# Row sums of the attention's first norm and unit rows formed by ScalarE's accumulator

## The edit

The mean, the variance and the squared length of the unit rows are formed by ScalarE. Before, VectorE took statistics of each 128x128 tile (`bn_stats`, `bn_aggr`), and summed squares that ScalarE had written with one 128x1024 Square. Now ScalarE passes over each tile with Copy and the accumulator's output (sum), with Square and the negated mean as bias (variance), and, after weight and bias, with Square (length). The copy's and the squares' outputs are written to a buffer and not read. VectorE makes the negated mean of the sums, the product of it and the inverse root, and the bound of the length. The third pass begins at step 21, where the one Square stood at step 22.

```diff
-                        if a is not None and j == A_AT + 4:
-                            rstd(S1, "A", a, 1, eps_a, 1)
+                        if a is not None and A_AT - 2 <= j < A_AT + 2:
+                            act.wait_ge(sems["x_loaded"], raised("x_loaded", a, 16))
+                            for t in range(2 * (j - A_AT + 2), 2 * (j - A_AT + 2) + 2):
+                                ins = s.activation(SQA[:, t, :], X[:, t, :], ACT.Copy, accum_out=S1["w1"][:, t:t + 1])
+                            if j == A_AT + 1:
+                                ins.then_inc(sems["sumX_done"], 1)
+                        if a is not None and j in (A_AT + 3, A_AT + 4):
+                            act.wait_ge(sems["meanX_done"], raised("meanX_done", a, 1))
+                            for t in range(TPC * (j - A_AT - 3), TPC * (j - A_AT - 2)):
+                                ins = s.activation(SQA[:, t, :], X[:, t, :], ACT.Square, bias=S1["nmr"][:, t:t + 1],
+                                                   accum_out=S1["w2"][:, t:t + 1])
+                            if j == A_AT + 4:
+                                ins.then_inc(sems["varX_done"], 1)
+                                act.wait_ge(sems["varX_done"], raised("varX_done", a, 1))
+                                inv_root(S1["rstd"][:, :], S1["lnv"][:, :], S1["w2"][:, :], 1.0 / H, eps_a[:, 0:1], 0.0,
+                                         "aA", a, 1).then_inc(sems["rstdA_done"], 1)
...
-                        if a is not None and j == A_AT + 15:
+                        if a is not None and j in (A_AT + 14, A_AT + 15):
                             act.wait_ge(sems["xln_done"], raised("xln_done", a, 1))
-                            s.activation(SQA, XL[:, :, :], ACT.Square).then_inc(sems["sqA_done"], 1)
+                            for t in range(TPC * (j - A_AT - 14), TPC * (j - A_AT - 13)):
+                                ins = s.activation(SQA[:, t, :], XL[:, t, :], ACT.Square, accum_out=ms[:, t:t + 1])
+                            if j == A_AT + 15:
+                                ins.then_inc(sems["sqA_done"], 1)
...
             def minus_mean(small, block_name, b):
 
                 dve.wait_ge(sems[f"rstd{block_name}_done"], raised(f"rstd{block_name}_done", b, 1))
-                v.scalar_tensor_tensor(out=small["nmr"][:, :], in0=small["mv"][:, :, 0], scalar=-1.0,
-                                       in1=small["rstd"][:, :], op0=ALU.mult, op1=ALU.mult)\
-                    .then_inc(sems[f"nmr{block_name}_done"], 1)
+                if block_name == "A":
+                    ins = v.tensor_tensor(out=small["nmr"][:, :], in0=small["nmr"][:, :], in1=small["rstd"][:, :],
+                                          op=ALU.mult)
...
             def a_norm(a, n):
 
-                if n < 4:
-                    dve.wait_ge(sems["x_loaded"], raised("x_loaded", a, 16))
-                    norm_in(S1, X, "A", a, range(2 * n, 2 * n + 2))
+                if n == 2:
+                    dve.wait_ge(sems["sumX_done"], raised("sumX_done", a, 1))
+                    v.tensor_scalar(S1["nmr"][:, :], S1["w1"][:, :], -1.0 / H, None, ALU.mult)\
+                        .then_inc(sems["meanX_done"], 1)
                 elif n == 5:
+                    dve.wait_ge(sems["meanX_done"], raised("meanX_done", a, 1))
                     minus_mean(S1, "A", a)
                 elif n == 16:
                     dve.wait_ge(sems["sqA_done"], raised("sqA_done", a, 1))
-                    step(v.tensor_reduce(ms[:, :], SQA, AX, ALU.add), "vA", a)
                     v.tensor_scalar(n2[:, :], ms[:, :], 1e-24, None, ALU.max).then_inc(sems["n2_done"], 1)
```

More of the change, by code:

```diff
@@ L228, in build_layer_stack @@
             ("x_loaded", 16), ("out_stored", 16),
-            ("vA", 7), ("vB", 22), ("vC", 12), ("vD", 16), ("vN", 1),
+            ("vA", 5), ("vB", 22), ("vC", 12), ("vD", 16), ("vN", 1),
             ("aA", 8), ("aB", 1), ("aC", 3), ("aD", 1),
-            ("mvA_done", 2), ("mvB_done", 1), ("mvC_done", 1), ("mvD_done", 1),
-            ("rstdA_done", 2), ("rstdB_done", 1), ("rstdC_done", 1), ("rstdD_done", 1),
+            ("mvA_done", 1), ("mvB_done", 1), ("mvC_done", 1), ("mvD_done", 1),
+            ("rstdA_done", 2), ("sumX_done", 1), ("meanX_done", 1), ("varX_done", 1), ("rstdB_done", 1), ("rstdC_done", 1), ("rstdD_done", 1),
             ("x1_done", 1), ("x2_done", 1), ("x3_done", 1), ("x3_centred", 1), ("x4_done", 1),
@@ L685, in _, with rstd @@
             s.activation(knT[:, :], PS[:, 6, :], ACT.Copy).then_inc(setup_a, 1)
-            def rstd(small, block_name, b, k, eps, step_k):
+            def rstd(small, block_name, b, k, eps, step_k, out_k=1):
                 act.wait_ge(sems[f"mv{block_name}_done"], raised(f"mv{block_name}_done", b, k))
@@ L840, in part @@
                 elif what == "a_out":
-                    rstd(S1, "A", b, 2, eps_l, 8)
+                    rstd(S1, "A", b, 1, eps_l, 8, 2)
                 elif what == "b_turn":
@@ L1049, in minus_mean @@
                 dve.wait_ge(sems[f"rstd{block_name}_done"], raised(f"rstd{block_name}_done", b, 1))
-                v.scalar_tensor_tensor(out=small["nmr"][:, :], in0=small["mv"][:, :, 0], scalar=-1.0,
-                                       in1=small["rstd"][:, :], op0=ALU.mult, op1=ALU.mult)\
-                    .then_inc(sems[f"nmr{block_name}_done"], 1)
+                if block_name == "A":
+                    ins = v.tensor_tensor(out=small["nmr"][:, :], in0=small["nmr"][:, :], in1=small["rstd"][:, :],
+                                          op=ALU.mult)
+                else:
+                    ins = v.scalar_tensor_tensor(out=small["nmr"][:, :], in0=small["mv"][:, :, 0], scalar=-1.0,
+                                                 in1=small["rstd"][:, :], op0=ALU.mult, op1=ALU.mult)
+                ins.then_inc(sems[f"nmr{block_name}_done"], 1)
             def d_out(d, n):
```

## The computation

```python
mu = jnp.mean(x, axis=-1, keepdims=True)
var = jnp.mean(jnp.square(x - mu), axis=-1, keepdims=True)
x = (x - mu) * jax.lax.rsqrt(var + LN_EPS) * ln_weight + ln_bias
Q = _l2_normalize(x)                       # x / max(sqrt(sum(x*x)), 1e-12)
s = clip(Q @ K.T, -1 + 1e-6, 1 - 1e-6)     # K: 512 unit rows
X = _l2_normalize((1 - arccos(s) / pi) ** 9 @ q_weight) + bias
```

## Where the time went without the edit

| | |
|---|---|
| median of 3 runs | 1665.66 us (1662.32 to 1666.2) |
| profiled execution | 1668.04 us, span 1666.3 us |
| TensorE matmul busy | 1277.2 us (77%) |
| VectorE (DVE) busy | 1303.2 us (78%) |
| ScalarE (ACT) busy | 1016.5 us (61%) |
| GpSimd (POOL) busy | 777.7 us (47%) |
| mean granted TensorE clock | 0.867 |

### Profiler output for the unedited kernel

One profiled execution on the slowest core, in us unless ns is written; L12 is line 12 of the kernel. 1 busy time (PEld: TensorE's weight loads), 2 busy tenths in 40 slices (PEclk: granted clock), 3 DMA queues, 4 the chain that ended last, 5 costly groups with the idle time before them and its releaser, 6 DMA issues.

```text
span 1666.3 us, 16085 instructions
## 1 busy us (share of the span) xinstructions
PE 1277.2 (77%) x5036; PEld 668.3 (40%) x5036; DVE 1303.2 (78%) x2428; ACT 1016.5 (61%) x1360; POOL 777.7 (47%) x476
## 2 busy tenths in 40 slices
PE   3289589858988888898888888888888886865633
PEld 1233343335325622482247423652257224641223
DVE  2533869996998799979998899979997996339821
ACT  3525766685667757686668666775767562464312
POOL 2001036823683458626663659165844573343311
PEclk9679779987999889997999799979998897877756
DMA  8000000001000100010000100010001000100001
GB/s 211 13 0 1 0 13 1 0 1 38 0 1 1 49 2 26 1 39 12 26 1 21 30 0 26 1 50 1 26 1 36 3 26 0 50 26 13 13 25 38
DMA packets 53334, 34.13 MB, mean 20 GB/s; under 512 B 7145, under 2 KB 50072, under 8 KB 53248
## 3 DMA queue, kind: packets, MB, share of 16 engines
q1 hardware_dynamic: 49152, 25.05, 5.3%
q0 software_dynamic: 4096, 8.05, 1.7%
HBM read 20.32 MB, written 13.11 MB: 20 GB/s over the span
## 4 chain that ended last, share of the span: by engine, by line
PE 38%; issue 26%; DVE 24%; ACT 6%; POOL 3%; DMA 1%; DVEq 0%; SPq 0%; POOLq 0%; ACTq 0%
PE PS L1323 7%; DVE wide L1034 5%; PE PS L1344 5%; PE PS L1468 3%; PE PS L1513 3%; PE PS L1500 3%; DVE bst L943 3%; PE PS L1391 3%; PE PS L1314 3%; DVE hidden L1104 2%; DVE wide L1163 2%; PE PS L1571 2%; PE PS L1353 2%; PE PS L1558 2%; PE PS L1519 1%
## 5 line engine op out<-in xcount | busy, mean ns | idle before, releaser
L1034 DVE TENSOR_TENSOR_SCAN wide<-wide,PS 128x1024 f32<-128x1024 f32 x256 | 583.8, 2280 | 46.6 <-PE PS L1353 39.0
L587 POOL TENSOR_TENSOR XS<-XS,wide 128x1024 f32<-128x1024 f32 x242 | 483.1, 1996 | 229.8 <-DVE clear_of L1045 222.2
L1323 PE MATMUL PS<-XT,w1b_s 128*128 128x512 f32 x512 | 311.1, 693 | 10.9 <-ACT hidden L766 10.9
L724 ACT ACTIVATE wide<-DT,nega 128x1024 f32<-128x1024 f32 x256 | 290.6, 1140 | 31.8 <-DVE wide L1034 29.2
L1344 PE MATMUL PS<-hidden,w2b_s 128*128 128x512 f32 x512 | 271.2, 612 | 10.1 <-DVE hidden L1104 9.8
L766 ACT ACTIVATE hidden<-PS,b_s 128x512 f32<-128x512 f32 x256 | 174.3, 682 | 156.7 <-DVE hidden L1104 91.3
L1104 DVE TENSOR_TENSOR hidden<-hidden,PS 128x512 f32<-128x512 f32 x256 | 168.2, 665 | 46.0 <-PE PS L1331 43.9
L1344 PEld LDWEIGHTS PS<-hidden,w2b_s 128*128 128x128 f32 x512 | 95.6, 193 | 132.6 <-issue 109.5
L1353 PE MATMUL PS<-bs3T,sel_bs 48*128 48x512 bf16 x512 | 109.8, 432 | 49.2 <-DVE wide L1034 47.3
L1323 PEld LDWEIGHTS PS<-XT,w1b_s 128*128 128x128 f32 x512 | 85.5, 203 | 88.2 <-issue 72.9
L629 POOL TENSOR_TENSOR DT<-DT,hidden 128x1024 f32<-128x1024 f32 x16 | 37.5, 2342 | 175.0 <-DVE bs L1254 155.7
(11 more groups left out here) (197 smaller groups left out, 2171.7 us busy)
## 6 DMA issues: line engine op xcount, KB each, us to landing
X<-_attn_hidden_states_dram SPq DMA_DIRECT2D x8, 512.0 KB, 4.1
XD<-slot_x SPq DMA_DIRECT2D x8, 512.0 KB, 4.9
slot_y<-Y SPq DMA_DIRECT2D x8, 512.0 KB, 3.2
out_dram<-Y SPq DMA_DIRECT2D x7, 512.0 KB, 3.5
w1d_s<-in_L_ffn_W_dram SPq DMA_DIRECT2D x1, 2048.0 KB
w2d_s<-in_L_ffn_W_dram SPq DMA_DIRECT2D x8, 256.0 KB
w1b_s<-in_L_ffn_W_dram SPq DMA_DIRECT2D x1, 1024.0 KB
w2b_s<-in_L_ffn_W_dram SPq DMA_DIRECT2D x8, 128.0 KB
```

The costliest lines, as they stand in the source:

```text
L587: g.tensor_tensor(out=YX[:, d, :], in0=YX[:, d, :], in1=HS[:, k % N_H, :], op=ALU.add)\
L724: s.activation(dA[:, k % N_A, :], DT[:, d, :], ACT.Exp, scale=nega[:, d, n_:n_ + 1])\
L1034: v.tensor_tensor_scan(HS[:, k % N_H, :], dA[:, k % N_A, :], flat(PS[:, bank:bank + 2, :]), 0.0, ALU.mult, ALU.add)\
L1323: m.matmul(PS[:, Z0 + j % 2, :], w1b_s[:, e, f * P:(f + 1) * P], XT1[:, h * CH:(h + 1) * CH], start=True, stop=True).then_inc(sems["z_ps_d ...
```

## Measured

Slower: a run takes 1.2% more time than it did.

| | before | after |
|---|---|---|
| median | 1663.99 us (4 runs, 1660.78 to 1666.2) | 1683.19 us (4 runs, 1682.33 to 1683.75) |
| profiled execution | 1668.04 us, span 1666.3 us | 1682.84 us, span 1681.0 us |
| ratio | | 1.0121, 95% interval 1.0103 to 1.0139 |

The kernel became 19 us slower. The two profiled spans differ by 14.7 us only, as the profiled execution of before was one of its longer ones; so the traces can account for 14.7 us.

A forecast was written before the change was run, and what follows sets the result against it. VectorE was taken to set the pace where a new row's norm runs beside scans. Six rows at 4.5 - 3.2 us gain 8 us, the first row loses about 3, net 5: 1661 us, range 1648 to 1675.

The forecast's parts named there:

- a new idle time of 3.2 us a turn on VectorE, charged for that early wait: ScalarE's wait for GpSimd's second affine pass moves ahead of the next Relu, giving 3.2 us new VectorE idle a row.
- 4.5 us a row leave VectorE: Per row, eight statistics, eight aggregates and one reduction leave VectorE, less one new tiny operation: about 4.5 us.
- about 3.3 us of it should be kept in the early steps: The 16 mean and variance slices stand where ScalarE is half idle, so about 3.3 us should be kept.
- a slice takes 0.45 us, near 10 us a row on ScalarE: 24 slices of 128x128 replace one Square on ScalarE, estimated at 0.45 us each, near 10 us a row.
- the first row loses 3 us: The first row has nothing beside it; ScalarE's slices cost more than VectorE's operations, about 3 us lost, partly hidden.
- The rival named in the forecast: Accumulator reads make slices 0.6 us or more, Relus held back, late stall over 5 us, near 1674 us; slower 0.23.

The follow-up runs named there:

- the early part alone: The changed kernel with the one Square at step 22 and VectorE's `tensor_reduce` put back, so only mean and variance on ScalarE: 1673.02 us, ratio 1.0047.
- the early slices without the relief: The kernel before with the 16 early slices and accumulator reads added on ScalarE, results unused, VectorE's statistics kept: 1668.4 us against 1661.36, ratio 1.0046.
- the relief without the slices: The kernel before without VectorE's eight statistics and eight aggregates of the attention's first norm, two memsets instead: 1661.11 us against 1661.36, ratio 0.9988.

## Review

### Why the prediction was wrong

**The outcome and its cause.** The forecast was 1661 us (1648 to 1675) and a small gain as the likeliest case; the kernel took 1683.19 us against 1663.99. The main cause is where ScalarE waits for GpSimd. ScalarE's stream is in order, and the change makes it wait for the norm's second affine pass at step 21 of the loop, ahead of a Relu that TensorE and VectorE need, where it had waited at step 22. With that one wait moved a step earlier in the kernel before, and nothing else, the kernel took 1680.38 us against 1664.67 (1.0096); with the changed kernel's last eight slices, and what follows them, moved a step later, it took 1661.51 us. The third pass alone, put into the kernel before, took 1684.49 us, as much as the whole change. The forecast saw this stall, and charged 3.2 us a row for it. It failed in the gain that was to outweigh the stall: 4.5 us a row were counted as won, and with the early part alone in place the turns stayed at 177.5 us.

**Step: a new idle time of 3.2 us a turn on VectorE, charged for that early wait.** Nearly right. In the changed kernel VectorE stood idle 2.85 us for the Relu in each of six turns, and 0.83 us more in most of them for a decay that the next four slices pushed back: (17.1 + 4.4) / 6 = 3.6 us a turn. The last 12 scans of a turn took 37.9 us there, and 34.4 us with the last pass one step later, so the stall cost 3.5 us; against 35.1 us before, 2.8 us are left. TensorE, idle 4.26 us, ran some 7 us at 1.2 GHz behind the stall. Over all six turns these scans grew by 16.2 us, and the first row began 2.8 us later: together 19.0 us, an estimate close to the 19.2 us between the medians, in which nothing of the early gain is left.

**Step: 4.5 us a row leave VectorE.** Too large. VectorE's busy time fell by 24.1 us over 8 rows, 3.0 us a row. The means of one instruction (0.278 us for the statistics, 0.152 us for the aggregates) were multiplied by counts, though such instructions overlap when they follow each other: before the change 128 statistics were busy for 28.0 us together and 320 aggregates for 25.5 us, so 0.219 and 0.080 us each. And the new small operation took 0.51 us where 0.16 us had been put. In the Trainium skill, "Perfetto Trace Analysis", section "Optimizing Scalar/DVE Operations", an operation of VectorE on SBUF has an overhead of about 60 ns, and the profiled latency holds it about twice, as the half for the write acknowledgement overlaps the next instruction. The trace agrees for the statistics: 0.278 less 0.219 us is 59 ns.

**Step: about 3.3 us of it should be kept in the early steps.** This step failed. The early steps did become shorter, by 2.2 us a turn, but the turn did not. In the kernel with VectorE's statistics left out and only two memsets in their place, the median was 1661.11 us against 1661.36, and the last three distances between turns were 177.5 us, exactly as before. In it TensorE's clock was still 0.61 of full speed in a window at the start of the turn in which it had been 0.99, and of the 2.2 us gained, 1.3 us were lost in the first scans and 0.9 us between the loops. The kernel before has one turn with the same 0.61, and there the same scans took 12.8 us in place of 11.5 us, with no instruction changed. So for the first scans the clock and the lost time go together; for the 0.9 us between the loops it is argued only, and no run set the clock by itself. The forecast looked for the limit only in the stage that gets shorter, and took VectorE's full busy share there (12.00 of 12 us) as proof that its time was the kernel's time.

**Step: a slice takes 0.45 us, near 10 us a row on ScalarE.** Each has two instructions of 0.30 (or 0.39) and 0.19 us, but they overlap: four slices took 1.18 us, and ScalarE's busy time rose 6.5 us a row. So slices were cheaper than forecast; the loss isn't a matter of their price. The Trainium skill, "ScalarE: Activation LUTs", section "What ACT_TABLE_LOAD costs", has an ACTIVATE with immediate operands at 186 ns + 0.833 ns per element, 93 ns more for a pointer operand, and 93 ns of overlap. For 128 elements that is an estimate of 293 and 386 ns, and the trace agrees with 296 and 390 ns.

**Step: the first row loses 3 us.** The number came out: its scans began 2.8 us later (244.0 against 241.2 us). That it is the slices' price is not shown, as the early slices without the relief made it 2.0 us, and the relief without the slices made it 3.5 us earlier.

**The rival named in the forecast** was dear slices that stall Relus, with an end near 1674 us. The late stall was the way it took, but from the place of the wait and not from the slices' price, which was 0.3 us and not 0.6: one Square in place of eight slices gave 1680.38 us.

**What stays open.** The early part alone measured 8.4 us slower (1673.02 against 1664.67), and the early slices without the relief 7.0 us slower. The first row explains 2.0 us of the latter; the rest appears in no trace here, as the profiled executions of both kernels were equally long. The parts do not add up to the whole either: the third pass alone cost 19.8 us and the early part alone 8.4 us, and both together 19.2 us. Nor is it shown why the clock rises later in the turn, or why the changed kernel with its last pass one step later is 11.5 us faster than the one with the early part alone.

### What to carry to other kernels

When work moves to an in-order engine, look at what each new wait stands in front of, not only at how busy the engine is: one step of a 32-step loop was worth 16 us here, and all the added instructions, with the wait back in its place, showed no loss (though the early ones alone cost 8.4 us, which is not explained). Take what leaves an engine from the busy time of its group divided by the count, not from the mean of one instruction. Before counting a shorter stage as a gain, compare the distance from turn to turn, and have one run that only leaves the work out: it shows what its absence is worth at its old place.

### What the runs showed of the hardware

- The accumulator's output is a second ScalarE instruction of 0.19 us that mostly overlaps: four 128x128 slices with four reads took 1.18 us, and one 128x1024 Square 1.06 us.
- A stall of TensorE had a cost after its end. It was busy 1.18 of 4 us, and the granted clock fell to 1.2 GHz for about 7 us; behind the same stall in another turn two matmuls of 128x512 took 2.08 us (1.12 us at 2.4 GHz).
- Two different kernels with 2.2 us less in the early steps of a turn repeated every 177.5 us, like the kernel before, with the granted clock rising later in the turn (0.61 for 0.99 in the same 4 us). The kernel before had 0.61 there in one turn as well, and the four scans around it took 12.8 us in place of 11.5 us.
